# Expert shares made by VectorE and spread by DMA instead of by TensorE, in an eight-core transformer kernel

### What is the reference?

```python
x = x + layernorm(attn0(layernorm(x)))      # (4, 1024, 256), 16 heads of 16, causal
x = x + layernorm(experts(layernorm(x)))    # mixture of 16 experts, see below
x = x + layernorm(attn1(layernorm(x)))      # causal, with ALiBi position terms
x = x + layernorm(x @ binarized(w).T + b)

def experts(x):          # topk_idx, topk_weight: 256 tokens x 4; inner width 176 per expert
    for each chosen (token, expert):
        h = silu(x @ gate[expert].T) * (x @ up[expert].T)
        out[token] += (h @ down[expert].T) * topk_weight
```

### Which lines change?

The shares are now made by VectorE in projection 0, with 16 experts x 8 blocks of tokens on the 128 partitions. They are stored to DRAM and read back by DMA, one row spread over the partitions that its expert owns, as a 128 x 256 f32 tile for every chunk. Six of these tiles are loaded with the first four chunks' weights during attention 0. GpSimd's preparation of the shares, the two share transposes and the 22 share matmuls of TensorE are gone. ScalarE waits for the stored shares ahead of attention 0.

The position rows of attention 1 are loaded with 16 DMAs instead of 32, ahead of the wait for the inverse sums rather than after chunk 14's weights. Output projection piece 0 is planned in two halves, and piece 1 runs after attention 0, between the token transposes and the first expert chunk. The planner's price of such a step falls from 1.8 to 0.9 or 1.2 us in layer 0.

```diff
 projections_of (layer 0)
-        return [("P", k, n - 2)] if n in (2, 3) else []
+        return [("P", k, 0, n - AT_FIRST_SUMS)] if 0 <= n - AT_FIRST_SUMS < DC else []
 planner
-            self.pe, self.from_values = self.pe + 1.8, True
+            self.pe, self.from_values = self.pe + (0.9 + 0.3 * (not s[3]) if self.layer == 0 else 1.8), True
+    def make_share(dve):      # called in projection 0 after lower(dve, 5)
+        picked, by_token = t["chosen_weights"], t["chosen_weights"].rearrange("e (p s k) -> e s p k", s=MT_TILES, k=TOPK)
+        dve.wait_ge(routing_loaded, 16 * 3)
+        link(nc.vector.scalar_tensor_tensor(picked, t["chosen"].bitcast(I32), t["expert_no"], picked, ALU.is_equal, ALU.mult))
+        nc.vector.reduce_sum(t["share"].rearrange("e (s p) -> e s p", s=MT_TILES), by_token, axis=AX_X).then_inc(share_made, 1)
 projection 0, sync
+            sp.wait_ge(share_made, 1)
+            for half in range(MT_TILES):
+                sp.dma_start(t["share_dram"][:, half * P:(half + 1) * P].rearrange("e (b p) -> e b p", p=NE),
+                             t["share"][:, half * NE:(half + 1) * NE]).then_inc(share_stored, 16)
 attention 0, scalar
+        if layer == 0:
+            act.wait_ge(t["share_stored"], 16 * MT_TILES)
 experts
+    def load_share(sp, f):
+        for e, first, end in owners_of(f):
+            sp.dma_start(t["expert_shares"][share_slots[f]][first:end], t["share_dram"][e:e + 1].to_broadcast([end - first, tokens]))\
+                .then_inc(weights_arrived[f % slots], 16)
 experts, preload during attention 0
-        sp.dma_start(owners[0:PARTS * NE, :], io["owners"]).then_inc(owners_loaded, 16)
+        sp.wait_ge(t["share_stored"], 16 * MT_TILES)
         for f in range(FIRST_IN_FLIGHT):
             load(sp, f)
+        for f in range(EARLY_SHARES):
+            load_share(sp, f)
 experts, sync
         for f in range(FIRST_IN_FLIGHT, slots):
-            if f == FIRST_IN_FLIGHT + 2:
+            if f == FIRST_IN_FLIGHT + 4:
+                t["position_rows"](sp)
                 sp.wait_ge(out0.inverse_loaded, 16 * DC * 2)
             load(sp, f)
+            if f >= EARLY_SHARES:
+                load_share(sp, f)
         for f in range(slots, chunks):
             sp.wait_ge(in_made, f - slots + 1)
             sp.wait_ge(down_done, f - slots + 1)
             load(sp, f)
-            if f == AT_POSITIONS:
-                t["position_rows"](sp)
+            load_share(sp, f)
 experts, vector
         out0.moments(dve, 0)
-        out0.moments(dve, 1)
         out0.add(dve, 0)
...
-        out0.add(dve, 1)
-        dve.wait_ge(share_turned, 1)
-        nc.vector.tensor_copy(shareT[0:PARTS * NE], ...).then_inc(shareT_done, 1)
...
         nc.vector.tensor_copy(normT[:, 0, 0:DC * tokens], turned[:, 0:DC * tokens]).then_inc(normT_done, 1)
+        out0.moments(dve, 1)
         for f in range(chunks):
+            if f == AT_INVERT + 1:
+                out0.add(dve, 1)
...
-            nc.vector.tensor_tensor(hiddenT[:, f % 3], hidden[:, f % 2], shares[:, f % 2], ALU.mult)
+            nc.vector.tensor_tensor(hiddenT[:, f % 3], hidden[:, f % 2], t["expert_shares"][share_slots[f]], ALU.mult)
 experts, tensor
-        for s in range(nt):
-            last = nc.tensor.transpose(shareT_bank[...], t["share_parts"][:, s]..., t["ident_b"][:])
...
         last.then_inc(transposed, 1)
+        out0.product(pe, 1)
         pe.wait_ge(normT_done, 1)
...
-            nc.tensor.matmul(shares[:, f % 2], owners[0:PARTS * NE, f * P:(f + 1) * P], shareT[0:PARTS * NE],
-                             start=True, stop=True).then_inc(share_made, 1)
```

More of the change, by code:

```diff
@@ L67 @@
 VALUES_MOST, START_WEIGHT = 3, 4.5
+AT_FIRST_SUMS = 1
 HALF = 4
@@ L94 @@
 LAG = 2
-AT_POSITIONS = 14
+EARLY_SHARES, LATE_SHARES = 6, 16
 AT_INVERT, AT_PRODUCT, AT_MOMENTS, AT_ADD = 1, 6, 7, 9
@@ L334, in sandwich @@
             inv_dram=nc.dram_tensor("inverses", [chunks, NG, GH, C], F32).ap(),
+            share_dram=nc.dram_tensor("shares", [NE, MT_TILES * P], F32).ap(),
             x=sb("x", [P, TB, D]),
@@ L392, in sandwich @@
         t["qT"].append(sb("qT1", [P, NG, 1, PAIRS, C]))
-        t["pos_k"] = sb("pos_k", [P, DC, PAIRS, S], BF16)
+        t["pos_k"] = sb("pos_k", [P, DC, S // C, PAIRS, C], BF16)
         t["pos_q"] = sb("pos_q", [P, DC, PAIRS, C], BF16)
@@ L411, in sandwich @@
         t["y_room"] = place(t["scratch"], P, [4, D])
-        t["expert_owners"] = place(t["scratch"], PARTS * NE, [CHUNKS * P], BF16)
-        t["expert_shareT"] = place(t["scratch"], PARTS * NE, [tokens], BF16)
+        t["expert_shares"] = [place(t["scratch"], P, [tokens]) for _ in range(EARLY_SHARES)]
+        t["expert_shares"] += [t["kT"][:, 0].rearrange("p a s -> p (a s)")[:, n * tokens:(n + 1) * tokens] if n < 8 else
+                               t["kT"][:, 1].rearrange("p a s -> p (a s)")[:, (n - 8) * tokens:(n - 7) * tokens]
+                               for n in range(LATE_SHARES - EARLY_SHARES)]
         t["w_down"] = [place(t["scratch"], P, [D]) for _ in range(FIRST_IN_FLIGHT)]
+        room[0] = 0
+        block = tokens * NE // P
+        t["chosen"], t["chosen_weights"], t["share"], t["expert_no"] = (place(probs, P, shape) for shape in (
+            [TOPK * block], [TOPK * block], [block], [1]))
         room[0] = 0
@@ L557, in project_qkv @@
         weights_loaded = [sem(n + f"weights_loaded{piece}") for piece in range(HALF + 1)]
[L558 to L561, removed]
+        (early_loaded, biases_loaded, routing_loaded, share_made, share_stored, masks_loaded, late_loaded, pos_loaded,
+         ones_set, constants_set, select_made, pool_chain, sizes) = (sem(n + name) for name in (
+             "early_loaded", "biases_loaded", "routing_loaded", "share_made", "share_stored", "masks_loaded",
+             "late_loaded", "pos_loaded", "ones_set", "constants_set", "select_made", "pool_chain", "sizes"))
+        t["share_stored"] = share_stored
         room = norm[:, 1].rearrange("p s d -> p (s d)")
@@ L566, in project_qkv @@
         size = t["x_own"][:, DC:2 * DC, :]
[L567 to L570, removed]
+        alpha = room[:, 0:8]
         binary = t["x_own"][:, 0:DC, :]
-        t["prepared"] = (3 + sum(2 * part + 1 for part in range(PARTS)) + 1 + MT_TILES * TOPK + TOPK - 1
-                         + 2 * PARTS - 1 + 1 + 4 * DC)
+        t["prepared"] = 3 + sum(2 * part + 1 for part in range(PARTS)) + 1 + 4 * DC
         t.update(masks_loaded=masks_loaded, late_loaded=late_loaded, pool_chain=pool_chain,
@@ L580, in project_qkv @@
     pieces = [slice(m * P, (m + 1) * P) for m in (0, 2, 1, 3)] + [slice(2 * D, 3 * D)]
-    masks = [(t["b_v"][:], io["b_v"]), (t["ident_b"][:], io["ident_b"])]
+    masks = [(t["b_v"][:], io["b_v"])]
     for half in range(2):
@@ L626, in sync @@
             sp.dma_start(b_rows, io["b_rows"]).then_inc(biases_loaded, 16)
-            for dst, src in ((idx, "topk_idx"), (chosen, "topk_weight"), (expert_no, "expert_no")):
-                sp.dma_start(dst, io[src]).then_inc(routing_loaded, 16)
+            for dst, name in ((t["chosen"].bitcast(I32), "topk_idx"), (t["chosen_weights"], "topk_weight")):
+                sp.dma_start(dst, io[name].rearrange("(o b p) s k -> o b (p s k)", o=1, b=P // NE).to_broadcast([NE, P // NE, TOPK * MT_TILES * NE]))\
+                    .then_inc(routing_loaded, 16)
+            sp.dma_start(t["expert_no"], io["expert_no"][0:1].rearrange("o (e b) -> e (o b)", b=1).to_broadcast([NE, P // NE]))\
+                .then_inc(routing_loaded, 16)
             for dst, src in late:
                 sp.dma_start(dst, src).then_inc(late_loaded, 16)
+            sp.wait_ge(share_made, 1)
+            for half in range(MT_TILES):
+                sp.dma_start(t["share_dram"][:, half * P:(half + 1) * P].rearrange("e (b p) -> e b p", p=NE),
+                             t["share"][:, half * NE:(half + 1) * NE]).then_inc(share_stored, 16)
         else:
@@ L642, in position_rows @@
                 for c in range(DC):
[L643 to L648, removed]
+                    keys = io["pos_k"].rearrange("r (g n h t) -> r g h n t", g=NG, n=S // C * PAIRS, h=2)
+                    sp.dma_start(t["pos_k"][at:at + POS_ROWS, c].rearrange("r u a t -> r (u a) t"),
+                                 keys[:, 2 * c + half, head]).then_inc(pos_loaded, 16)
+                    queries = io["pos_q"][2 * c + half].rearrange("r (a h) t -> r h a t", h=2)
+                    sp.dma_start(t["pos_q"][at:at + POS_ROWS, c], queries[:, head]).then_inc(pos_loaded, 16)
     def columns(i):
@@ L680, in vector @@
                 centre_biases(dve)
+            if layer == 0 and i == HALF + 1:
+                make_share(dve)
             if i % HALF:
@@ L772, in gpsimd @@
             ln.root(pool, 4, 4, 8)
-            for step in (prepare_biases, prepare_shares, prepare_binary):
+            for step in (prepare_biases, prepare_binary):
                 step(pool)
@@ L824, in prepare_biases @@
```

(83 more changed lines are left out.)

9 lines of the change are left out of this document (2 added, 7 removed).

### What did one profiled run look like?

How to read it: one execution, slowest core, us unless ns; L and a number is a source line. 1 busy time by engine, 2 the same in 40 slices (tenths; PEclk the granted TensorE clock), 3 DMA queues, 4 the chain that set the end, 5 groups by cost and what they waited for, 6 DMA issues and landing times.

```text
span 384.3 us, 6955 instructions; the slowest of 8 cores (381.8 to 384.3 us)
## 1 busy us (share of the span) xinstructions
PE 358.2 (93%) x2828; PEld 201.3 (52%) x2828; DVE 248.4 (65%) x438; ACT 165.3 (43%) x236; POOL 71.9 (19%) x132
## 2 busy tenths in 40 slices
PE   8999998999799899998999999999999899999984
PEld 3464644544334343445777776667663444544643
DVE  3576798988888994153535843444549898886082
ACT  1445304556656568872101123212340166668422
POOL 8305880211101013222300200000000000000032
PEclk9999999999999999998999999999999999999998
DMA  6324000000001602004493810000020000000001
GB/s 157 106 67 151 2 3 3 15 22 15 21 3 37 172 10 68 16 2 104 112 316 59 249 39 0 3 0 0 2 55 2 2 2 3 3 2 5 2 0 55
DMA packets 16141, 18.09 MB, mean 47 GB/s; under 512 B 4349, under 2 KB 11581, under 8 KB 16110
## 3 DMA queue, kind: packets, MB, share of 16 engines
q1 hardware_dynamic: 14446, 15.48, 14.6%
q0 software_dynamic: 1664, 2.17, 2.4%
HBM read 15.22 MB, written 0.66 MB: 41 GB/s over the span
## 4 chain that ended last, share of the span: by engine, by line
PE 75%; DVE 11%; ACT 8%; issue 3%; POOL 1%; DMA 1%; POOLq 0%; SPq 0%; DVEq 0%; ACTq 0%
PE psum L1165 12%; PE psum L1581 11%; DVE tops L1209 8%; PE psum L1152 7%; ACT prob L1186 7%; PE psum L1100 7%; PE psum L954 6%; PE psum L1599 6%; PE psum L1127 5%; PE psum L971 5%; PE psum L999 4%; PE psum L468 3%; PE psum L1373 3%; PE psum L982 1%; PE psum L1588 1%
## 5 line engine op out<-in xcount | busy, mean ns | idle before, releaser
L1186 ACT ACTIVATE prob<-psum 128x1024 f32<-128x1024 f32 (+3 forms) x128 | 110.1, 892 | 86.5 <-PE psum L1152 85.4
L1209 DVE TENSOR_REDUCE tops<-psum 128x2 f32<-128x1024 f32 (+3 forms) x120 | 132.8, 1149 | 18.2 <-PE psum L1127 17.7
L1165 PE MATMUL psum<-prob,val 128*32 128x512 f32 (+7 forms) x640 | 61.6, 465 | 0.9 <-ACT prob L1186 0.9
L1152 PE MATMUL psum<-qT,kT 64*128 64x512 f32 (+7 forms) x320 | 55.6, 387 | 2.5 <-DVE tops L1209 1.5
L1127 PE MATMUL psum<-kT,qT 64*128 64x512 f32 (+3 forms) x288 | 55.6, 411 | 1.9 <-ACT prob L1186 1.6
L509 POOL TENSOR_SCALAR shifted<-moments 128x2 f32<-128x2 f32 (+1 forms) x18 | 4.0, 222 | 191.3 <-ACT scratch L495 101.3
L1477 ACT ACTIVATE prob<-psum 128x256 f32<-128x256 f32 x22 | 8.4, 383 | 62.1 <-PE psum L1581 62.1
L1152 PEld LDWEIGHTS psum<-qT,kT 64*128 64x128 f32 x320 | 27.6, 187 | 12.4 <-DVE tops L1209 7.1
L1127 PEld LDWEIGHTS psum<-kT,qT 64*128 64x128 f32 x288 | 26.0, 186 | 13.4 <-ACT prob L1186 6.4
L1243 POOL DMA_DIRECT2D norm<-heads x32 | 15.8, 502 | 82.7 <-ACT heads L1195 82.7
L1100 PE MATMUL psum<-later_keys,eyes 64*128 64x256 bf16 (+2 forms) x288 | 26.6, 263 | 4.9 <-ACT prob L1186 2.8
(11 more groups left out here) (128 smaller groups left out, 408.9 us busy)
## 6 DMA issues: line engine op xcount, KB each, us to landing
prob<-in_w_in SPq DMA_DIRECT2D x14, 256.0 KB, 3.7
prob<-in_w_down SPq DMA_DIRECT2D x14, 128.0 KB, 4.4
w_qkv<-in_w_in SPq DMA_DIRECT2D x6, 256.0 KB, 5.4
norm<-heads POOLq DMA_DIRECT2D x32, 32.0 KB, 1.8
scratch<-in_w_down SPq DMA_DIRECT2D x8, 128.0 KB, 6.1
normT<-inverses POOLq DMA_DIRECT2D x4, 256.0 KB, 4.5
w_qkv<-in_w_qkv SPq DMA_DIRECT2D x1, 768.0 KB
x<-in_x SPq DMA_DIRECT2D x2, 256.0 KB, 3.3
```

The costliest lines, as they stand in the source:

```text
L1152: last = nc.tensor.matmul(psum[:, slot_bank(s) + half, (a - a0) * (q1 - q0):(a - a0 + 1) * (q1 - q0)], kT[halves[half], g, a, kb * P:(kb + ...
L1165: last = nc.tensor.matmul(accs[h * VW:(h + 1) * VW, k % 2, q0 - qc * C:C], val[:, g, kb, h * VW:(h + 1) * VW], prob[:, v % PROBS, h // 2, ...
L1186: nc.scalar.activation(prob[:, v % PROBS, a0:a0 + per, :, 0:q1 - q0].rearrange("p a h q -> p h a q"), psum[:, slot_bank(s):slot_bank(s) + ...
L1209: nc.vector.reduce_max(tops[:, k, 0 if masked else 1, :, a0:a0 + per, j], psum[:, slot_bank(s):slot_bank(s) + 2, 0:per * keys] .rearrange( ...
```

### How long did it take before?

| what | value |
|---|---|
| median of 3 runs | 386.34 us (386.08 to 388.27) |
| the profiled execution | 386.07 us |
| its span, slowest core | 384.3 us |
| TensorE (PE) busy | 358.2 us, 93% |
| VectorE (DVE) busy | 248.4 us, 65% |
| ScalarE (ACT) busy | 165.3 us, 43% |
| PE share of the chain that ended last | 75% |

### What was predicted before the run?

The prediction took TensorE to set the pace in the expert stage. Its savings summed to 7.6 us, less about 1 us for places where less work returns nothing: 6.6 us gained, 379.8 us, between 376.5 and 383.3 us.

### What happened to the run time?

The edit hardly moved the run time (-0.44%).

The changed kernel takes 385.73 us (median of 12 runs), and the ratio of its runs to those of the kernel before is 0.9956 (95% interval 0.9936 to 0.9976). It is faster by 0.4%, or about 1.7 us. The times of the kernel before gather near 386.2 and near 388.2 us. How many of each a series holds moves a ratio by some tenths of a per cent.

What follows compares the result with a forecast made beforehand.

Steps and rivals of the forecast that it cites:

- A delay of a few us is hidden: Expert stage: extra DMA competes with the inverse sums, but the pieces needing their scaling come some 5 us later.
- The share term: Expert chunks: the share matmul, 0.21 us on the chain in each of 22 chunks, leaves TensorE, saving 4.6 us.
- the 1 us taken off: Attention 0's tail nearly bound by ScalarE, attention 1's projection waiting for ScalarE and VectorE: about 1 us not gained.
- The other terms at the head: Head of expert stage: token norm idle 1.0 us, normT copy wait 0.75, first chunk's matmuls 1.0, share transposes 0.24.
- the idle time ahead of the token norm: Head of expert stage: TensorE's idle 1.0 us goes, as the norm is ready when attention 0 ends.
- piece 1 covered the copy of normT: Behind the token transposes: output piece 1, moved there, covers TensorE's 0.75 us wait for that copy.
- the first chunk's matmuls: First expert chunk: eight matmuls took 3.13 us against 1.7 to 1.9 later; closing the gaps saves 1.0 us.
- The worst case: Attention 0 and expert stage: late row maxima, inverses or weights cost over 8 us, ending at about 388 us.
- Late inverses or weights stall the chunks: Expert stage: TensorE's chunks held up by late loads, part of the over 8 us in all.
- The other half of that sentence: Attention 0: early share tiles hold up the row maxima, part of the over 8 us in all.

### Why was the prediction wrong?

**The outcome.** It forecast 379.8 us (376.5 to 383.3), a gain of 6.6 us. The ratio measured is 0.9956, a gain of about 1.7 us. The direction was right, and the size was not.

**The main cause.** The change takes 9 to 10 us of work and idle time off TensorE, and gives most of it back as a wait for DMA in the expert stage. In the changed kernel TensorE stands for 4.9 us on the slowest core until GpSimd has scaled the output pieces with the inverse softmax sums, and the lower clock behind that wait costs 1.6 us more. The sums come late because SyncE's loads go ahead of GpSimd's store and load of them. With the position rows moved behind chunk 14, and the loads of chunks 6 and 7 (weights and share tiles) behind the sums, that wait is gone. But then the share tiles come late instead. With the loads ordered as before and output piece 0 one block later, the kernel runs at 0.9976 of the kernel before. With the 2.1 MB of tiles of chunks 6 to 21 left out as well, it runs at 0.9734 (377.27 us), 8 to 9 us less. With as many DMAs issued, but eight partitions at most written by each, it runs at 0.9758. So the bytes and packets cost, and not the count of DMAs.

Against the run without late tiles, with the loads as before and output piece 0 one block later, the changed kernel loses 8.1 us on the slowest core: 2.3 us ahead of the first chunk, 4.3 us in chunks 0 to 6 with the wait for the sums, 1.6 us in output pieces 2 and 3 at the lower clock, and nothing in chunks 7 to 21.

**"A delay of a few us is hidden" was the step that failed.** The prediction saw the extra 128 KB per chunk and the position rows competing with the inverse sums, and allowed some 5 us of slack. On the slowest core the scaling with those sums began 19.3 us after the first chunk instead of 12.1, 7.2 us later. At the same time the output pieces that need them became due sooner, since the seven chunks ahead had 4.5 us less work. TensorE stood for 4.9 us there (2.9 to 4.9 over the cores). It came back at a lower clock: the slowest core shows a granted clock of 0.83 from 195 to 205 us, which is part of the stretch at 1.2 GHz and the rest at 2.4, and the eight matmuls of piece 2 took 2.94 us instead of 1.73.

The delay has two parts. GpSimd waited 4.6 to 6.3 us over the cores for its small store of the sums, against 1.5 to 1.9 before, and 5.9 to 8.1 us for its load of them, against 3.6 to 4.5. With the position rows moved behind chunk 14 the wait for the load fell to 3.5 to 4.8 us, and that for the store stayed at 5.3 to 6.4. With the loads of chunks 6 and 7 also behind the sums, the wait for the store fell to 1.5 to 2.3 us. The prediction named the position rows. It did not name these two chunks, which the change also put ahead of the sums.

The store is issued by GpSimd and the loads by SyncE, and still one delays the other. The Trainium skill says so in DMA: Bandwidth & Descriptors, section Issuing engines are not separate DMA queues: DMAs started by different engines run on the same 16 DMA engines and interleave. The trace agrees, with the 4.6 to 6.3 us against 1.5 to 1.9.

**None of the three orders of loads tried repairs it.** With the position rows moved behind chunk 14, the wait for the inverse sums fell from 3.4 to 1.0 us on the slowest core, but TensorE waited 9.5 us there for share tiles, and the kernel was slower than before (ratio 1.0134). With the loads of chunks 6 and 7 also held back it stayed slower (1.0103). The wait only moved. The weights and position rows alone do fit: without the late tiles no wait for a load was over 0.8 us.

**The tail of attention 0: a loss that the prediction did not have.** It took the pieces of the output projection for movable at no cost, and read the new place of the first half of piece 0, one block earlier, without asking what it waits for. That half needs a PSUM slot that ScalarE frees, and in the new place the scores in that slot had only just been issued. TensorE waited 2.0 us, against 0.3. Behind it, the granted clock was 0.66 from 160 to 165 us on three of the cores, the slowest among them, and eight matmuls that take 1.00 us took 1.86. So attention 0 ended 1.8 us later than before on the slowest core instead of some 2 us earlier. With both halves one block later, and nothing else changed, the wait was 0.3 us, the tail 11.4 us long instead of 13.6 or 15.1, and the ratio 0.9925 instead of 0.9956. That is about 1.2 us of the time, by two ratios whose intervals overlap; the span of the slowest core got 1.5 us shorter.

**The gain on TensorE was under-counted.** The share matmul was priced at its own 0.21 us in the chain, 4.6 us for 22 chunks. A plain chunk shrank from 3.00 to 2.59 us, because the four down matmuls behind it fell from 1.06 to 0.86 us as well. That is 0.41 us, twice the price. But in four of the chunks, where matmuls of projection 1 stand ahead of the down matmuls, these stayed at 1.06 us and almost nothing was saved (0.06 us in all). The share term is thus about 18 x 0.41 = 7.4 us instead of 4.6, an estimate from the chunks measured. That in places less work returns nothing was expected, within the 1 us taken off, but as waits for ScalarE and VectorE. The other terms at the head held: the idle time ahead of the token norm went, piece 1 covered the copy of normT, and the first chunk's matmuls fell from 3.13 to 1.74 us (1.4 us, against the 1.0 counted). The run without late tiles, with the loads as before and output piece 0 one block later, shows the whole: its last down product ends at 255.93 us on the slowest core instead of 265.00, 9.1 us earlier.

**The worst case was named, but its share was too small.** "Late inverses or weights stall the chunks" is what happened. The other half of that sentence did not happen: in attention 0, from 60 to 155 us, TensorE's longest wait for the row maxima's DMA was 0.2 us before and after, although six share tiles more are loaded there.

**What stays open.** The stage as a whole is not short of DMA. From 175 to 260 us the 16 DMA engines were busy 0.47 to 0.52 of the time over the cores with the change, and 0.34 to 0.36 before. The tiles are missing at certain points, above all at chunk 6, and whether one or two tiles more loaded during attention 0 would have saved the gain was not run. Nor was the changed order without late tiles. For the wait ahead of the inverse sums, the weights and the tiles of chunks 6 and 7 were not told apart. And each tile reads the same one or two rows of DRAM up to 128 times; whether that, or the bytes alone, makes a tile slow was not tested, as the run with eight partitions cuts both.

### What carries over to other kernels?

Work taken off the busiest engine and handed to DMA has to be paid from that stage's DMA time, which also gets shorter by what the engine saves. The average over the stage does not show whether it fits: here the DMA engines were half idle, and TensorE still waited. Look at each stretch, at what is queued ahead of the transfer that is due next, and at small round trips above all. Before a step is moved earlier in a fixed order, ask which buffer it takes and who frees that last: a wait there can also lower the clock behind it, as on three of eight cores here.

### What was not expected of the hardware?

- A small matmul of 48 rows costs more than its own time. The share matmul took 0.21 us in the chain, and the four matmuls behind it took 1.06 us instead of 0.86. Without it a chunk is 0.41 us shorter. But where other small matmuls stood between it and the down matmuls, taking it away saved at most 0.02 us a chunk. The reason was not tested.
- Share tiles of 1 KB rows took 88 us of DMA engine time per MB, against 58 for the traffic before. Contention may be part of it. The Trainium skill, in DMA: Bandwidth & Descriptors, section Specifications, gives 512 B as the smallest transfer that reaches line rate; these rows are above that, and here the measured cost per byte was higher all the same.
- The same wait of 2.0 us of TensorE ahead of output piece 0, on all eight cores, was followed on three of them by part of a stretch at 1.2 GHz (granted clock 0.66 from 160 to 165 us, where 1.00 is 2.4 GHz) and on five by none. It made the tail 1.5 us longer on those three. The three profiled kernels with this wait have 24 cores. On the ten where the matmuls behind the wait began by 160.00 us the lower clock followed, and on the fourteen where they began at 160.10 us or later it did not.
